# Moving the values' projection and its copy one position sooner in the second half of a two-layer transformer kernel

### What does this kernel compute?

```python
x = x + _L0_attn_ref(_layernorm(x), ...)     # softmax(q k / sqrt(8)) v, full
x = x + _L0_ffn_ref(_layernorm(x), ...)      # base + the adapter of the expert with the least loss
# _L1_attn_ref, the layer that the change acts in:
qkv = x @ W_attn
q, k, v = jnp.split(qkv, 3, axis=-1)         # each to 16 heads of 8
q = _apply_rope(q, cos, sin)
k = _apply_rope(k, cos, sin)
att = jnp.einsum('bhqd,bhkd->bhqk', q, k) * (1.0 / np.sqrt(D))
att = jnp.where(causal, att, -jnp.inf)
att = jax.nn.softmax(att, axis=-1)
y = jnp.einsum('bhqk,bhkd->bhqd', att, v)
x = x + y.transpose(0, 2, 1, 3).reshape(B, T, C) @ W_proj
x = x + _L1_ffn_ref(_layernorm(x), ...)      # sigmoid(xr W_r) * (relu(xk W_k)^2 W_v)
```

### What does the change do?

In the second table of `AT`, which holds for the second half, the position of the values' matmuls goes from 4 to 3, and that of their copy on ScalarE from 5 to 4. In TensorE's order the two matmuls now come after the query and key projections of position 3 and ahead of the scores of position 4. In ScalarE's order the two copies now come after the two swap copies of position 4 and ahead of the exponential of position 5. No other line differs.

```diff
-    dict(TX=0, F_DOWN=1, F_GRAM=1, F_TX=2, M_V=2, LAST_PV=2, QK=3, F_LOSS=3, V=4, TOUT=6, TMAX=7, F_UP=6, M_TX=8,
+    dict(TX=0, F_DOWN=1, F_GRAM=1, F_TX=2, M_V=2, LAST_PV=2, QK=3, F_LOSS=3, V=3, TOUT=6, TMAX=7, F_UP=6, M_TX=8,
          TBACK=10, M_KR=9, F_H=10, Y=11, PV_AFTER=3,
          M_STATS=0, STATS=1, F_STATS=1, M_CENTRE=4, F_MOMENTS=2, M_GATE=3, M_MIXED=6, F_EXPERT=4, COSINES=5,
          F_CENTRE=6, DIVIDE=7, ROPE_SUM=8, F_UPDATE=7, CENTRE=9, F_BIAS=11, UPDATE=11,
-         M_SQUARE=0, MOVE_X=1, F_HID=2, OUT=3, F_MOVE_X=3, SWAP=4, MOVE_Q=4, MOVE_K=4, MOVE_V=5, MOVE_MAX=8,
+         M_SQUARE=0, MOVE_X=1, F_HID=2, OUT=3, F_MOVE_X=3, SWAP=4, MOVE_Q=4, MOVE_K=4, MOVE_V=4, MOVE_MAX=8,
```

### What does the profiler show before the change?

How to read it: one execution, slowest core, us unless ns; L and a number is a source line. 1 busy time by engine, 2 the same in 40 slices (tenths; PEclk the granted TensorE clock), 3 DMA queues, 4 the chain that set the end, 5 groups by cost and what they waited for, 6 DMA issues and landing times. The chain is left out here.

```text
span 1177.3 us, 37307 instructions
## 1 busy us (share of the span) xinstructions
PE 1130.8 (96%) x13132; PEld 809.7 (69%) x13132; DVE 951.7 (81%) x2399; ACT 815.6 (69%) x1793; POOL 588.3 (50%) x1131
## 2 busy tenths in 40 slices
PE   3899999999999999999999999999999999999995
PEld 2456677677777767777666677777777777777664
DVE  4878888888888888888886778888889889898653
ACT  2278767777777777777677666777777777777572
POOL 4423233232323323233333666787787777777562
PEclk9899999999999999999999999999999999999897
DMA  5765443534334343443434334545445455554300
GB/s 146 217 154 142 104 103 87 117 88 104 97 91 112 87 111 84 104 102 87 108 78 106 80 96 97 124 118 122 118 116 126 112 129 128 122 121 117 91 17 18
DMA packets 113707, 126.06 MB, mean 107 GB/s; under 512 B 15697, under 2 KB 103922, under 8 KB 104306
## 3 DMA queue, kind: packets, MB, share of 16 engines
q1 hardware_dynamic: 113090, 123.41, 43.3%
q10 hardware_dynamic: 432, 0.27, 0.1%
HBM read 84.32 MB, written 37.75 MB: 104 GB/s over the span
## 5 line engine op out<-in xcount | busy, mean ns | idle before, releaser
L600 ACT ACTIVATE probs<-b 128x512 f32<-128x512 f32 x896 | 530.0, 597 | 276.0 <-PE b L1104 271.6
L790 DVE TENSOR_REDUCE negmax<-a 128x2 f32<-128x512 f32 (+1 forms) x896 | 599.9, 682 | 124.1 <-PE a L1081 116.3
L1081 PE MATMUL a<-kstack,qstack 72*128 72x256 bf16 (+1 forms) x2048 | 353.3, 265 | 13.8 <-DMA kstack<-parts_scratch 9.5
L1104 PE MATMUL b<-qstack,kstack 75*128 75x256 bf16 (+1 forms) x2048 | 345.3, 260 | 2.2 <-ACT probs L600 1.8
L1081 PEld LDWEIGHTS a<-kstack,qstack 72*128 72x128 bf16 x2048 | 174.7, 99 | 123.5 <-DVE negmax L790 48.8
L1127 PE MATMUL o<-probs,vpad 128*32 128x256 f32 (+1 forms) x4096 | 246.7, 358 | 2.1 <-POOL probs L468 2.1
L468 POOL TENSOR_SCALAR_AFFINE_SELECT probs<-probs 128x256 f32<-128x256 f32 (+1 forms) x384 | 184.4, 488 | 76.6 <-ACT probs L600 72.9
L1104 PEld LDWEIGHTS b<-qstack,kstack 75*128 75x128 bf16 x2048 | 182.6, 98 | 27.6 <-ACT probs L600 5.3
L479 POOL TENSOR_TENSOR resid<-qk,parts 128x512 f32<-128x512 f32 x64 | 76.6, 1196 | 188.8 <-ACT parts L649 188.5
L1127 PEld LDWEIGHTS o<-probs,vpad 128*32 128x32 f32 x4096 | 109.3, 109 | 81.0 <-issue 16.0
L1078 PE MATMUL a<-mask,ident_bf 128*128 128x256 bf16 (+1 forms) x384 | 120.2, 313 | 2.0 <-DMA kstack<-parts_scratch 1.9
(11 more groups left out here) (137 smaller groups left out, 1683.9 us busy)
## 6 DMA issues: line engine op xcount, KB each, us to landing
qstack<-parts_scratch SPq DMA_DIRECT2D x192, 192.0 KB
kstack<-parts_scratch SPq DMA_DIRECT2D x192, 192.0 KB
parts_scratch<-parts SPq DMA_DIRECT2D x64, 384.0 KB, 2.6
parts_scratch<-parts SPq DMA_DIRECT2D x64, 128.0 KB, 2.5
out_dram<-x_sb SPq DMA_DIRECT2D x32, 128.0 KB, 6.9
x_sb<-in_x_dram SPq DMA_DIRECT2D x7, 512.0 KB, 4.2
qstack<-maxT SPq DMA_DIRECT2D x64, 24.0 KB
w_late<-in_w_late_dram SPq DMA_DIRECT2D x2, 672.5 KB, 5.7
```

The source lines that it names most:

```text
L600: nc.scalar.activation(probs[:, layer.probs_at(it.n, c), :], bank_b[c % 2][:, :], ACT.Exp)\
L790: nc.vector.tensor_reduce(out=negmax[:, it.n % 2, qt, heads[0]:heads[-1] + 1], in_=bank_a[c % 2][:, :].rearrange("p (h k) -> p h k", k=key ...
L1081: mm = nc.tensor.matmul(ps[:, i * keys:(i + 1) * keys], qstack[0:KROWS, it.n, h * T + qt * P:h * T + qt * P + P], kstack[0:KROWS, it.n, h ...
L1104: mm = nc.tensor.matmul(bank_b[c % 2][:, i * nq:(i + 1) * nq], kstack[0:KROWS + MROWS, it.n, h * T + kt * P:h * T + kt * P + P], qstack[0: ...
```

### How fast was the old version?

| | before |
|---|---|
| median of 3 runs | 1180.8 us |
| the profiled execution | 1179.01 us, span 1177.3 us |
| TensorE matmul busy | 1130.8 us (96%) |
| VectorE busy | 951.7 us (81%) |
| ScalarE busy | 815.6 us (69%) |
| GpSimd busy | 588.3 us (50%) |
| granted TensorE clock, mean | 0.987 |

### Did it help?

The kernel now needs 0.83% more time.

The changed kernel took 1189.03 us (median of 8 runs, 1185.99 to 1194.55), the kernel before 1180.94 us in the 8 runs it has by then. The ratio is 1.0083, with a 95% interval of 1.0068 to 1.0099: slower by 0.8%.

What follows compares the result with a forecast made beforehand. The prediction took TensorE to bound the second half, its matmuls without a hole in a step of about 15.6 us. Its sum was 1180.8 + 8 - 1 = about 1188 us, with a range of 1182.5 to 1193.

Steps and rivals of the forecast that it cites:

- slower, at 1188 us: Whole kernel: predicted 1188 us, range 1182.5 to 1193, with a chance of 0.83 for slower by over 0.2%.
- TensorE sets the pace: Second half: TensorE's matmuls run without a hole in a step of about 15.6 us; earlier values gain it nothing.
- the wait for the exponential of position 5: Scores of position 7: that exponential ends 0.75 to 0.89 us later, slack 0.56 us, so TensorE waits 0.2 to 0.35 us.
- which chain sets the delay: Steady step: the exponential's delay counts; rope product and maxima on VectorE come later too, their wait inside that delay.
- 0.28 us a step: Second half: TensorE's wait in each of the 28 steps with swap copies, 28 x 0.28 = about 8 us lost.
- 1 us back in the early steps: Steps with feed-forward work: the output transposes' 2.5 us wait mostly goes, values' matmuls may wait for another copy; 1 us gained.

### Why was the prediction right, and which step failed?

**Right: slower, at 1188 us.** The forecast was 1188 us, with a range of 1182.5 to 1193; the kernel took 1189.03 us. That TensorE sets the pace, so that a new wait is paid in full and moving work sooner brings it nothing, held in the steady steps: a step grew from 15.59 to 16.04 us, and with the copy alone moved it stayed at 15.60 us.

**Right: the wait for the exponential of position 5.** The prediction let this exponential end 0.75 to 0.89 us later, against a slack of 0.56 us, and put the wait at 0.28 us in its sum. The exponential ended 0.77 us later, and the scores of position 7, which overwrite its bank, started 0.27 us late.

**Wrong: which chain sets the delay.** The prediction said that the rope product and the maxima behind it on VectorE come later too, but that their wait falls inside the delay of the exponential. It is the other way round. The main cause of the slowdown is the values' matmuls standing ahead of the scores of position 4. They take 0.45 us of TensorE, so the exponential of position 4, the swap copies, the rope product, the token mixes and the weighing of the output all come 0.45 us later, and the gated part's key product at position 9 waits for that weighing with almost no slack: it started 0.40 us late, the matmuls behind it 0.45 us. TensorE loses these 0.45 us at whatever waits it meets on the way; the wait for the exponential is a part of them. Moving the matmuls alone, with the copy left where it was, gave no wait at position 7 and the same step of 16.04 us (1192.86 us, ratio 1.0109); moving the copy alone left the step at 15.60 us (1176.63 us, ratio 0.9978). Swap copies put ahead of the exponential of position 4, with both moves, made the rope product start on time and brought the step to 15.74 us; the 0.15 us left over against 15.59 us are mixes that took 0.17 us longer, beside a mask of GpSimd.

**Wrong in size: 0.28 us a step.** The sum had 28 steps of 0.28 us, 8 us, for 22 steady and six early steps. The steady steps, between the query projections at 741.95 and 1094.91, took 352.96 us, against 343.44 us before: 9.5 us more, 0.43 us in each.

**Wrong in sign: 1 us back in the early steps.** The wait of the output's transposes for the values' copy did not go (2.5 us before, 2.4 after), because the copies, now behind a later exponential and later swap copies, started only 0.05 us sooner (by a steady step: 3.91 instead of 3.96 us after the query projection). The new wait of the values' matmuls for the feed-forward copy was 1.7 us in three steps. From query projection to query projection the six early steps together took 1.7 us more (113.31 against 111.66 us). With the copy moved alone the 2.5 us of waiting went, and the six steps took 109.35 us.

**What hid the two misses, by luck.** Over all 28 steps the trace has 11.2 us more, where the forecast had 7. But from the last query projection to the end the profiled execution took 92.0 us, against 93.3 us before, 1.3 us less (and 0.2 us less ahead of the first query projection of the second half). One wait there, of TensorE's weight loads for a transfer into the key stack, was 2.1 us before and 1.0 us after. The clock differs as well. These are two windows of the kernel before, from 25 to 35 us behind its last swap copies, at 1086.20 (start and end, length, busy us of TensorE's matmuls, its weight loads, VectorE, ScalarE and GpSimd, then the granted TensorE clock, and the DMA share and GB/s):

```profile
1111.20:1116.20 5.00, 4.45 (x31) 3.03 (x35) 2.60 (x7) 2.10 (x4) 1.92 (x5) 0.58 0.01 2
1116.20:1121.20 5.00, 5.00 (x51) 3.73 (x47) 2.14 (x4) 1.96 (x4) 2.47 (x8) 0.74 0.00 0
```

Here the granted clock was at its lower level, 0.5 (1.2 GHz), for about 6.8 of the ten us, behind five in which TensorE's matmuls were busy for 3.64. After the change the same windows (1122.60 to 1132.60) have a granted clock of 1.00. Both have more time at 0.5 in the last 25 us. In four more traces (matmuls alone, copy alone, swap copies sooner with both moves and with neither) the stretch to the end took 89.1 to 91.1 us, and 91.1 us is that with neither move. So the 93.3 us of the kernel before are the longest, and nothing shows that the 1.3 us follow from the change. In all, the difference came to 9.6 us in the traces, and to 8.1 us in the medians, close to the 7 us of a sum whose parts were not all right.

### What carries over to other kernels?

When work moves sooner on the engine that sets the pace, follow what it pushes back, not what it brings forward: here ScalarE's copies, and VectorE's chain behind them, hung on the scores behind which the matmuls had stood. Follow every chain that starts there to the place where the pacing engine takes it up again, and subtract each slack by itself; the delay paid is the largest of what is left over, not the first that is found. A table that moves a producer and its copy together should be run in halves: one half cost 1.1%, the other gained 0.2%.

### What did the runs show of the hardware that I had not expected?

VectorE's instructions that read two SBUF tensors took longer, the more of a GpSimd mask was still to run when they started. In the kernel before, the mask of position 5 and the first of the two token mixes (timeline of 1010.75 to 1011.30, which holds the first mix alone):

```profile
1010.60 0.63 POOL L468 TENSOR_SCALAR_AFFINE_SELECT probs<-probs 128x512 f32<-128x512 f32 x1
1010.81 0.70 DVE L950 SCALAR_TENSOR_TENSOR m_mixed<-m_delta,w_late,m_xnT 128x256 f32<-128x256 f32 x1
```

The mask had 0.42 us to run; the mix took 0.70 us and ended 0.28 us behind it (1011.51, 1011.23). The shortest mix from 780 to 1080 us, in the same kernel, took 0.47 us. With both moves and the swap copies sooner (964.90 to 965.70):

```profile
964.94 0.64 POOL L468 TENSOR_SCALAR_AFFINE_SELECT probs<-probs 128x512 f32<-128x512 f32 x1
964.99 0.87 DVE L950 SCALAR_TENSOR_TENSOR m_mixed<-m_delta,w_late,m_xnT 128x256 f32<-128x256 f32 x1
```

Here the mask had 0.59 us to run, and the mix took 0.87 us and again ended 0.28 us behind it. With only the swap copies sooner (the kernel before otherwise), the rope product, the maxima and the mixes ran earlier still, and the mixes and the mask that started behind the first of them took longer:

```profile
964.59 1.37 DVE L950 SCALAR_TENSOR_TENSOR m_mixed<-m_delta,w_late,m_xnT 128x256 f32<-128x256 f32 x2
964.86 0.83 POOL L468 TENSOR_SCALAR_AFFINE_SELECT probs<-probs 128x512 f32<-128x512 f32 x1
```

And the groups of VectorE from 780 to 1080 us in that run: busy us, mean ns of one:

```profile
L950 DVE SCALAR_TENSOR_TENSOR m_mixed<-m_delta,w_late,m_xnT 128x256 f32<-128x256 f32 x38 | 25.8, 718 | 0.0
L851 DVE TENSOR_TENSOR qk<-roped 128x512 f32<-128x512 f32 x19 | 17.3, 911 | 0.0
```

In the kernel before, in the same stretch, a mix took 584 ns in the mean and the rope sum 680 ns. With both moves and the swap copies sooner a mix took 672 ns and the rope sum 681 ns. The rope product, which reads one of its tensors from PSUM, kept its time (692 ns before, 674 with only the swap copies sooner). With only the swap copies sooner the rope product started 0.37 us sooner, but the maxima behind the longer rope sum ended 0.19 us later (9.27 instead of 9.08 us after the query projection), and the mask matmul of position 11 that waits for them started at 9.33 instead of 9.14 us. The step became 0.17 us longer, 15.76 instead of 15.59 us.

The Trainium skill, page "SBUF — State Buffer", section "SBUF: two separate sides", says that VectorE and GpSimd share one pair of SBUF ports as an exclusive lock, which a VectorE operation with two SBUF inputs needs against a GpSimd operation that reads SBUF, and that whoever comes second waits until the other is done. By that rule the traces agree: a mix that starts second ends 0.28 us behind the mask, whether 0.42 or 0.59 us of the mask were left; the mask that started second took 0.83 us instead of 0.63; and the rope product, with one input in SBUF, did not change. That a lock is the reason was not tested by a run of its own.
